# Transposing 113 instead of 128 rows of the attention outputs on TensorE

## What was changed

The transposes of the outputs take the first 113 partitions of `yT` (up to the sum of the last head) and stream the first 113 rows and columns of the identity. Each piece of `sh_ps` is written in its first 113 columns. The number of instructions and the waits are the same.

```diff
+Y_ROWS = 32 * (HQ - 1) + HS + 1
...
                 elif name[:1] == "Y":
                     pe.wait_ge(yT_ok, k * 4 + s)
                     for t in range(NT):
-                        last = nc.tensor.transpose(to[:, P * t:P * (t + 1)], yT[:, (s + 1) % 2, P * t:P * (t + 1)],
-                                                   ident[:])
+                        last = nc.tensor.transpose(to[:, P * t:P * t + Y_ROWS],
+                                                   yT[0:Y_ROWS, (s + 1) % 2, P * t:P * (t + 1)],
+                                                   ident[0:Y_ROWS, 0:Y_ROWS])
```

## The computation

```python
def attn(x, W_dq, W_uq, W_dkv, W_uk, W_uv, W_o):      # on layernorm(x)
    k_eff = (W_dq.T @ W_uq.T @ W_uk).reshape(nh, hs, kvl)
    v_eff = (W_uv.T @ W_o.T).reshape(kvl, nh, hs).transpose(1, 0, 2)
    c_kv = x @ W_dkv.T
    q = (x @ W_dq.T @ W_uq.T).reshape(B, T, nh, hs).transpose(0, 2, 1, 3)
    q_lat = jnp.einsum('bhtd,hdl->bhtl', q, k_eff)
    attn = jnp.einsum('bhtl,bsl->bhts', q_lat, c_kv) / math.sqrt(hs)
    attn = softmax(where(causal_mask, -inf, attn))
    ctx = jnp.einsum('bhts,bsl->bhtl', attn, c_kv)
    return jnp.einsum('bhtl,hld->bhtd', ctx, v_eff).transpose(0, 2, 1, 3).reshape(B, T, C)

x = x + attn(layernorm(x))
x = x + tanh(layernorm(x) @ weight @ aux_weight1 @ aux_weight2 + bias)
```

## Baseline

| | before |
|---|---|
| median of three runs | 1515.19 us (1514.07 to 1515.91) |
| the profiled execution, its own time | 1516.09 us |
| its span in the profile | 1514.5 us |
| TensorE busy | 1479.1 us (98%) |
| weight loads busy | 909.9 us (60%) |
| VectorE busy | 1175.8 us (78%) |
| ScalarE busy | 1041.6 us (69%) |
| GpSimd busy | 694.1 us (46%) |
| granted TensorE clock | 0.989 of full speed |

### One profiled run, no edit

One profiled execution on the slowest core, in us unless ns is written; L12 is line 12 of the kernel. 1 busy time (PEld: TensorE's weight loads), 2 busy tenths in 40 slices (PEclk: granted clock), 3 DMA queues, 4 the chain that ended last, 5 costly groups with the idle time before them and its releaser, 6 DMA issues.

```text
span 1514.5 us, 36031 instructions
## 1 busy us (share of the span) xinstructions
PE 1479.1 (98%) x11802; PEld 909.9 (60%) x11802; DVE 1175.8 (78%) x5070; ACT 1041.6 (69%) x2081; POOL 694.1 (46%) x1485
## 2 busy tenths in 40 slices
PE   6999999999999999999999999999999999999995
PEld 3556666666666666666666666666666666665653
DVE  4887787887787887787887787887787887787771
ACT  2576777776777776777776777776777776777763
POOL 2343444453445453445453445454445454445332
PEclk9899999999999999999999999999999999999997
DMA  6343334343334343334343334343334343333220
GB/s 158 88 114 99 104 103 119 90 124 99 103 104 118 90 125 100 101 106 120 87 127 100 100 107 118 88 127 99 100 107 117 90 127 99 100 107 102 76 72 28
DMA packets 171327, 156.78 MB, mean 104 GB/s; under 512 B 21831, under 2 KB 171143, under 8 KB 171143
## 3 DMA queue, kind: packets, MB, share of 16 engines
q1 hardware_dynamic: 171142, 154.50, 36.1%
HBM read 35.32 MB, written 16.78 MB: 34 GB/s over the span
## 4 chain that ended last, share of the span: by engine, by line
PE 91%; ACT 3%; issue 2%; DVE 2%; POOL 1%; DMA 1%; POOLq 0%; DVEq 0%; ACTq 0%
PE pv_ps L821 19%; PE s_ps L804 18%; PE st_ps L791 17%; PE pv_ps L723 7%; PE pv_ps L770 7%; PE st_ps L786 7%; PE sh_ps L742 4%; PE sh_ps L753 4%; PE sh_ps L746 4%; PE sh_ps L738 2%; ACT yT L507 1%; ACT xn2T L466 1%; PE sh_ps L759 1%; PE sh_ps L749 1%; DVE scrap L597 1%
## 5 line engine op out<-in xcount | busy, mean ns | idle before, releaser
L597 DVE CUSTOM_DVE_ANT_0 scrap<-s_ps,causal 128x512 bf16<-128x512 f32 (+3 forms) x2048 | 896.1, 485 | 253.2 <-PE s_ps L804 249.6
L502 ACT ACTIVATE probs<-st_ps 128x512 f32<-128x512 f32 x1280 | 695.1, 601 | 141.9 <-PE st_ps L791 140.8
L804 PE MATMUL s_ps<-ks,qs 96*128 96x512 bf16 (+3 forms) x2048 | 467.0, 302 | 3.0 <-DMA ks<-kpart 1.3
L791 PE MATMUL st_ps<-qs,ks 99*128 99x512 bf16 (+3 forms) x2048 | 443.4, 299 | 0.0
L786 PE MATMUL st_ps<-after,ident_b 128*128 128x256 bf16 (+1 forms) x1280 | 322.1, 252 | 1.5 <-DMA qs<-nmT 0.6
L821 PE MATMUL pv_ps<-probs,vv 128*32 128x512 f32 (+3 forms) x4096 | 302.2, 435 | 1.6 <-ACT probs L502 1.3
L791 PEld LDWEIGHTS st_ps<-qs,ks 99*128 99x128 bf16 x2048 | 200.9, 98 | 118.1 <-issue 31.3
L804 PEld LDWEIGHTS s_ps<-ks,qs 96*128 96x128 bf16 x2048 | 183.7, 98 | 141.7 <-issue 78.9
L428 POOL TENSOR_TENSOR x<-x,yb 128x256 f32<-128x256 f32 x128 | 93.3, 729 | 352.8 <-DVE yb L610 352.8
L821 PEld LDWEIGHTS pv_ps<-probs,vv 128*32 128x32 f32 x4096 | 125.8, 109 | 199.8 <-issue 164.3
L507 ACT ACTIVATE yT<-pv_ps 128x512 f32<-128x512 f32 x128 | 76.6, 598 | 199.9 <-PE pv_ps L821 199.9
(11 more groups left out here) (103 smaller groups left out, 1559.5 us busy)
## 6 DMA issues: line engine op xcount, KB each, us to landing
qs<-qpart SPq DMA_DIRECT2D x384, 128.0 KB, 2.4
ks<-kpart SPq DMA_DIRECT2D x384, 128.0 KB, 2.4
xin<-x SPq DMA_DIRECT2D x32, 512.0 KB, 3.6
x<-x SPq DMA_DIRECT2D x32, 512.0 KB, 4.0
out<-xo SPq DMA_DIRECT2D x64, 256.0 KB, 2.3
qs<-nmT SPq DMA_DIRECT2D x128, 12.0 KB
wa<-w_a SPq DMA_DIRECT2D x2, 256.0 KB, 3.5
woT<-w_oT SPq DMA_DIRECT2D x1, 256.0 KB, 3.4
```

The lines of the kernel that those rows point to most:

```text
L502: nc.scalar.activation(probs[p_slot(par, s, 0, u)][:, b, :], st_ps[:, v % DEEP, :], ACT.Exp, scale=SCALE).then_inc(exp_ok, 1)
L597: last = nc.vector.tensor_tensor_reduce(scrap[:, (n * UNITS + i) % DEEP, at:at + w], s_ps[:, (n * UNITS + i) % DEEP, at:at + w], causal[:, ...
L791: last = mm(to[:, at:at + T - P * j], ks[par][0:K_ST, h, P * j:P * (j + 1)], qs[par][0:K_ST, h, P * j:], start=False, stop=True, skip_grou ...
L804: last = mm(s_ps[:, (n * UNITS + i) % DEEP, at:at + P * (j + 1)], qs[to][0:ROWS, h, P * j:P * (j + 1)], ks[to][0:ROWS, h, 0:P * (j + 1)], ...
```

## Timing with the edit

About level: a run takes 0.26% less time than it did.

| | before | after |
|---|---|---|
| median | 1515.89 us (9 runs, 1514.07 to 1517.13) | 1511.88 us (9 runs, 1510.11 to 1513.93) |
| ratio of after to before | | 0.9974, 95% interval 0.9964 to 0.9984 |
| span of the profiled execution | 1514.5 us | 1509.7 us |

The kernel is faster by 4.0 us; by the interval, 2.4 to 5.5 us. The spans of the two profiles lie 4.8 us apart.

The account below looks back on a forecast made before the run. TensorE, busy 98% of the span with 91% of the chain, was taken as the bound; 15/128 of the transposes' 54.5 us is 6.4 us, counted as 5.8 us, giving 1509.4 us, range 1507.4 to 1513.8.

Parts of the forecast that it names:

- the streaming: Output transposes on TensorE: streamed columns set the 0.11 us spacing, so 113 columns for 128 save 15/128 of 54.5 us, 6.4 us.
- The rival for no change: Weight load of each output transpose, still 128 columns, sets the spacing: only 1.6 us gained, 1513.6 us; chance of same 0.20.
- The rival for a slower kernel: Cut output transposes lose their single pass and stream 113 columns twice: about 41 us more, 1556 us; chance of slower 0.05.
- they lie on the path in almost every step: Output transposes, between one score product and the next, hold 54.5 us of the chain, nearly all their 56 us.

## Afterwards

### Why the prediction had the direction and the streaming right, and the path wrong in one step of four

The kernel became faster by 4.0 us (1515.89 to 1511.88, ratio 0.9974, interval 0.9964 to 0.9984), because TensorE, which sets the pace of most steps, streams 113 columns for 128 in each output transpose. A group of four transposes became 0.05 us shorter in all 128 steps. Three of the four steps of a sequence became shorter by that: 11.344 to 11.294, 12.121 to 12.073 and 10.824 to 10.777 us. The third stayed at 11.197 us, because there VectorE and not TensorE sets the pace. Over all steps, from the first output product to the last, that is 4.6 us (1429.6 to 1425.0), inside the interval of 2.4 to 5.5 us. The prediction was 1509.4 us, 5.8 us below the 1515.19 known then, with 1507.4 to 1513.8 as its range: the time lies inside, the saving came out smaller.

**The spacing of the transposes is set by streaming.** The prediction read this from the spacing of 0.11 us for 128 columns against 0.22 us for 256 of the same type (0.86 ns per column by these rows, where it wrote 0.83 to 0.85). It holds: the spacing went from 109 to 97 ns, 12 ns for 15 columns, 0.8 ns each. The granted clock was 1.00 (the 2.4 GHz level) from 760 to 800 us of either trace. An estimate by the Trainium skill's page "TensorE: Matmul & The Clock Gate", section "Back-to-back issue gap" (columns over 2.4 GHz and 2.5 ns, its formula for an isolated product at full clock), with every float32 column counted twice, is 109.2 and 96.7 ns; both traces agree. The double count is read from the trace, where 512 bf16 columns and 256 float32 columns both take 0.22 us.

**The weight load does not hold them back.** The rival for no change was that the load, which keeps its 128 columns, sets the spacing. Its record is as long as before (140 and 141 ns), but products that each need such a load now start 97 ns apart, which a load that set 109 ns would not allow. The loads did lose rows, from 128 to 113, but loads do not go by rows in these traces: the bf16 loads of 128 columns with 128, 99 and 96 rows take 97, 98 and 98 ns on average. The distance from the fourth transpose to the score product behind it, whose load is the same in both kernels, also went from 109 to 97 ns. The Trainium skill's page "TensorE: Matmul & The Clock Gate", section "LDWEIGHTS (loading the stationary operand)", says that the load's time goes with the columns and not with the rows; the two records, with 128 and 113 rows, agree. Its formula, columns over 1.2 GHz, is an estimate of 107 ns for this load, more than the 97 ns that were measured between products; the measurement decides.

**The cut tile keeps its single pass.** The rival for a slower kernel, a second pass over the columns, did not come: 512 calls left 512 records, with a median of 260 ns for 273.

**The step that failed is "they lie on the path in almost every step".** The prediction took the transposes' 3.6% of the chain that ended last for 54.5 us on the path, nearly all of their 56 us, and counted 5.8 us of saving: of 6.4 us by the columns, 0.6 was taken off for steps where the chain goes through ScalarE or VectorE. That term was mis-sized; 1.8 us were lost, 1.6 of them in one kind of step. In one step of four, the third of each sequence, they have slack. There VectorE works with hardly a break for about 3.3 us, from a maximum whose scores stand ahead of the transposes, through the normalisation, the bias sum of the last product and three more maxima, and only the end of this run frees the bank that a score product behind the transposes writes. In the kernel before, the load of that product starts 3.35 us after the start of VectorE's run, in the kernel after again 3.35 us: TensorE arrives 0.05 us earlier and waits 0.05 us longer (the group of three products takes 0.82 for 0.77 us). The fourth step has such a run too, with a bias sum of its own, but there other products stand ahead of that load: in the kernel before it starts at 816.24 us, 0.33 us after VectorE has freed the bank, and the step keeps its gain.

Three runs show that this is the cause. With the smaller transposes in the third step alone, that step kept its 11.197 us and its wait grew by the same 0.05 us. With VectorE's bias sum in that step cut to half its columns, which leaves the second 128 tokens of each sequence without it, and the old transposes, the step alone became shorter, 11.197 to 11.083 us, and the kernel took 1513.27 us: VectorE held it. With that sum cut and the smaller transposes, the third step gained too (11.083 to 11.035 us), and from the first output product to the last the change was worth 6.3 us, as against 4.6 us without the cut. 96 steps at 0.048 us make the 4.6 us; 128 at 0.049 make the 6.3.

**What the chain of waits hid.** The chain of the kernel before passed straight along TensorE through that place (start, us, what):

```profile
804.79 0.61 PE s_ps L804 x3
```

This one piece of three score products is 0.61 us long, but their 1024 columns take 0.44 us at the pace of the trace (512 in 0.22 us). The wait was inside the piece and counted as TensorE's. The wait of 0.49 us of that load, put down to VectorE, stood in the timeline, and the list of waits had it as one of the smaller rows (us in all, times, longest):

```profile
PEld s_ps L804 <- DVE mx L597: 23.1, 46, 1.3
```

With the average occupancy of VectorE (78%) as the measure of its room, the prediction did not look in the steps for the one where VectorE was the slower engine.

### What to carry to other kernels

Take a share of the chain that ended last as the most that a cut in it will give (here 6.4 us by the share, 4.6 in the steps): follow the engine from the cut to its next wait in each kind of step, and where that wait ends on a run of another engine that began ahead of the cut, count nothing for that step. Where a saving comes out as a simple fraction of what was counted (here three quarters), line the two traces up by a marker of each step and compare the periods; a few nanoseconds per step which the total time, scattered over 3 us, hides are told apart there. Unused columns of a padded tile cost TensorE streaming time in a transpose, and cutting them left the weight load as it was.

### What the runs showed of the hardware

Float32 transposes that each need a fresh load of 128 float32 columns were started 97 ns apart, although the record of each load is 141 ns long: the loads overlap the products and, by their records, each other. A square of 113 by 113, no multiple of 32, was taken at 0.86 ns per column (97 ns), the full one at 0.85 (109 ns).
